# Adaptive-norm block: the feed-forward weights prepared inside the last steps of the attention stage, and eight residual buffers

## Chip, cores and metric

The kernel runs on the eight cores of one Trainium2 chip. Each core computes one of the eight batch rows with its own copy of the weights, and the cores exchange nothing. The time is the device time of the slowest core in microseconds (us). Three runs of the kernel before took 2789.4 to 2794.55 us, with a median of 2793.51.

## The reference

For `x` of shape (8, 4096, 1024) and a condition vector `c` per row:

```python
mod = silu(c) @ wmod -> sa, ca, ga, sb, cb, gb      # ga, gb pushed away from 0 to |.| >= 0.25
h = layernorm(x) * (1 + ca) + sa
x = x + ga * mixer(h)
h = layernorm(x) * (1 + cb) + sb
x = x + gb * ffn(h)

mixer: z = causal_conv4(h @ in_proj_w); value, gate, score = z
       phi = value * theta (4 angles); poly(value) * cos/sin(phi), weighted by exp(score) * decay
       running sums over tokens, divided by the running weight, RMS-normalized, @ W_re / W_im
       y * silu(gate) @ out_proj_w
ffn:   two linear layers 1024 -> 4096 -> 1024, each with rmsnorm, an 8-bit rounding of the input
       by its row maximum, and weights rounded to -1, 0, 1 by the mean of |w| over the whole matrix;
       an exact gelu in between
```

The mean of |w| is taken over the whole matrix, so no entry of a feed-forward matrix can be rounded before the whole matrix has been read once.

## The kernel before

The program of a core has three stages.

**Setup** computes the modulation rows and loads the mixer's weights.

**Stage A, the mixer**, works on tiles of 512 tokens (`NT` = 8 tiles), and in each tile on 8 groups of 128 channels, so there are `NG` = 64 group steps. All five engines run the same loop over `g` (from -3 to `NG` + 4, lines 509, 678, 834 and 975), each with its own part of a step, written out in order; semaphores tie them together. It is a software pipeline. In step `g` TensorE projects the inputs of group `g+3` (`ap_z`, `ap_zg`), ScalarE evaluates sines of group `g+1` (`aa_sincos`) and squares of group `g` (`aa_sq`), VectorE does the convolution of `g+2` (`av_conv`), the weighting, scan and sums of `g` (`av_scan`) and the gate product of `g-1` (`av_yg`). GpSimd copies the halo of `g+3` and the scan carry of `g` (`ag_halo`, `ag_carry`). After the eight groups of a tile, its tail runs in steps 0 to 4 of the following tile: the norm (`av_sarg`, `aa_s`), the gate factors in steps 1 and 2 (`ap_sr`, `av_u`), and in steps 3 and 4 the output projection and the residual add (`ap_o`, `av_res`), in eight quarters `q` of 128 tokens x 512 channels. The last tile has its tail in steps 64 to 68, where no group is left.

A residual quarter is loaded from `x` into `xr`, added in place from PSUM, and stored to `xmid` in HBM. There are two `xr` buffers, so the load of quarter `q` waits until quarter `q-2` is stored (`a_xload`, line 432). Loads and stores are all issued by SP, in the order load q, store q-1.

**Between the stages** the feed-forward weights are prepared: 32 chunks of 1 MB, 16 of w1 and 16 of w2, go through two staging buffers `wst` (`wq_sync`). ScalarE casts a chunk to bf16 (`wq_scalar`), VectorE sums its absolute values (`wqv_reduce`). When all 16 chunks of w1 are summed, TensorE adds over the partitions (`wq_tensor`) and VectorE derives the scale (`wqv_scale`); it then rounds each w1 chunk in three passes (`wqv_w1`) while the w2 chunks arrive. After all, ScalarE scales the w2 chunks (L1095), and VectorE rounds them and multiplies with `gb` (`wqv_w2`).

**Stage B, the feed-forward**, works on 32 units of 128 tokens. Per unit: layer norm and quantization on VectorE (`bv_stats`, `bv_ln`, `bv_q1`), a DMA transpose, four times 16 matmuls of the first layer (`bp_w1`, L1451), bias add on VectorE (`bv_gin`), gelu on ScalarE (`ba_gelu`), maximum and quantization, a second transpose and 64 matmuls of the second layer (`bp_w2`, L1466).

## Time and profile before

The profiled execution took 2790.67 us; its slowest core (core 3) has a span of 2788.8 us from its first to its last instruction, and a mean granted TensorE clock of 0.871.

| engine | busy us | share of the span |
|---|---|---|
| TensorE (PE) | 2114.9 | 76% |
| VectorE (DVE) | 2058.6 | 74% |
| ScalarE (ACT) | 1559.8 | 56% |
| GpSimd (POOL) | 504.5 | 18% |

These are averages over stages with different limits. The attention stage fills the span from some 180 us to 1669 us, the weight preparation the time to 1824 us, and from 1901 us on TensorE runs the feed-forward with hardly a gap. Of all cores the spans lie between 2764.1 and 2788.8 us.

### The profile page before, as it was taken

The numbers are of one execution on the slowest core, as the hardware profiler recorded it, in microseconds if no ns is written. First come the engines' busy times: TensorE is split into PE (matmuls) and PEld (weight loads), VectorE is DVE, ScalarE is ACT, GpSimd is POOL, SyncE is SP. The second block draws the span as 40 slices with busy tenths as digits, with TensorE's granted clock in tenths as the row PEclk, the third lists the DMA queues.
The fourth block names the chain that finished last, engine by engine and source line by source line (L and its number), as shares of the span: only waits on it lengthen the run. The fifth ranks groups of instructions, "written<-read, shape, count | busy, mean of one in ns | idle before, by whom it ended". The sixth has DMA issues, their size and how long they took to land.

```text
span 2788.8 us, 30727 instructions; the slowest of 8 cores (2764.1 to 2788.8 us)
## 1 busy us (share of the span) xinstructions
PE 2114.9 (76%) x8490; PEld 911.5 (33%) x8490; DVE 2058.6 (74%) x2345; ACT 1559.8 (56%) x1678; POOL 504.5 (18%) x1242
## 2 busy tenths in 40 slices
PE   5937678676787877878868650018999999999998
PEld 0212333233333333333323220003444444444443
DVE  0248798897888978889789724987777777777773
ACT  0048897786887878868688503454333333333331
POOL 0000100000100000000000000014444444444441
PEclk9868898898898988989979775558999999999999
DMA  9810011102111011111200118712433333334342
GB/s 253 271 45 16 12 47 57 58 20 65 46 46 66 23 64 43 38 55 41 69 8 23 61 53 268 241 49 54 94 79 93 80 92 79 94 77 99 72 91 57
DMA packets 221383, 216.12 MB, mean 77 GB/s; under 512 B 172904, under 2 KB 173033, under 8 KB 216990
## 3 DMA queue, kind: packets, MB, share of 16 engines
q1 hardware_dynamic: 218158, 202.76, 25.5%
q0 software_dynamic: 3056, 11.40, 1.8%
q8 instruction: 70, 1.15, 0.2%
q14 instruction: 99, 0.81, 0.1%
HBM read 144.19 MB, written 33.57 MB: 64 GB/s over the span
## 4 chain that ended last, share of the span: by engine, by line
PE 43%; DVE 19%; ACT 13%; DMA 9%; DVEq 6%; issue 5%; SPq 2%; ACTq 2%; POOLq 0%; POOL 0%
PE psO L1466 16%; PE psH L1451 15%; DVE So L638 5%; DMA xmid<-xr 4%; DVE phi L593 3%; DVE SC L626 2%; ACT phi L785 2%; DVE cv L604 2%; DMA wst<-w1T 2%; PE psR L284 2%; PE psZg L906 2%; ACT SC L777 2%; DMA xr<-x 2%; PE psQ L938 2%; DVEq L615 2%
## 5 line engine op out<-in xcount | busy, mean ns | idle before, releaser
L1451 PE MATMUL psH<-w1q,q1f 128*128 128x512 bf16 x2048 | 453.3, 382 | 62.2 <-ACTq L1427 34.5
L1466 PE MATMUL psO<-w2q,q2f 128*128 128x512 bf16 x2048 | 450.2, 381 | 7.0 <-DMA q2f<-q2h 7.0
L1425 ACT ACTIVATE h_act<-psH 128x1024 bf16<-128x1024 f32 x128 | 131.1, 1024 | 534.5 <-DVEq L1347 529.4
L1451 PEld LDWEIGHTS psH<-w1q,q1f 128*128 128x128 bf16 x2048 | 201.4, 98 | 308.8 <-issue 71.2
L638 DVE TENSOR_TENSOR_SCAN So<-mask,psm 128x2063 bf16<-128x2063 bf16 x64 | 285.3, 4458 | 13.6 <-issue 13.4
L1466 PEld LDWEIGHTS psO<-w2q,q2f 128*128 128x128 bf16 x2048 | 201.2, 98 | 251.0 <-issue 11.4
L906 PE MATMUL psZg<-zg,dg 128*128 128x512 f32 x512 | 251.2, 635 | 12.8 <-POOLq L494 12.8
L490 POOL COPY zv<-halo 128x3 f32<-128x3 f32 x64 | 20.3, 317 | 1289.4 <-ACT zg L757 1289.4
L938 PE MATMUL psQ<-sq,gs_sb 128*32 128x512 bf16 x512 | 159.7, 468 | 104.3 <-ACT sq L803 104.3
L772 ACT ACTIVATE SC<-phi 128x2048 bf16<-128x2048 f32 x64 | 122.3, 1911 | 151.5 <-DVE phi L593 150.6
L1343 DVE SCALAR_TENSOR_TENSOR psH<-psH,cB,b1B 128x1024 f32<-128x1024 f32 x128 | 165.2, 1290 | 36.2 <-PE psH L1451 27.5
L593 DVE SCALAR_TENSOR_TENSOR phi<-cv,th_sb,phi 128x512 f32<-128x512 f32 x256 | 174.8, 743 | 1.9 <-issue 1.9
L1351 DVE TENSOR_REDUCE cB<-h_act 128x1 f32<-128x1024 bf16 x128 | 156.1, 1220 | 24.1 <-issue 24.1
L785 ACT ACTIVATE phi<-cv,th_sb 128x512 int32<-128x512 f32 x256 | 162.9, 709 | 0.0
L626 DVE TENSOR_TENSOR SC<-SC,g_bf 128x4096 bf16<-128x4096 bf16 x64 | 146.7, 2292 | 15.3 <-issue 15.3
L604 DVE SCALAR_TENSOR_TENSOR cv<-zv,wcv_sb,cv 128x512 f32<-128x512 f32 x192 | 143.9, 749 | 16.7 <-POOLq L494 6.8
L928 PE MATMUL psYa<-SC,bd_sb 128*128 128x256 bf16 x512 | 87.3, 328 | 85.2 <-DVE SC L642 85.2
L906 PEld LDWEIGHTS psZg<-zg,dg 128*128 128x128 f32 x512 | 98.4, 203 | 148.4 <-issue 148.4
L1428 ACT ACTIVATE junk<-h_act 128x1024 bf16<-128x1024 bf16 x128 | 135.3, 1057 | 13.1 <-issue 0.4
L1174 POOL TENSOR_SCALAR cB<-cB 128x1 f32<-128x1 f32 x192 | 133.8, 697 | 33.3 <-issue 33.3
L887 PE MATMUL psZv<-hbf,win 128*128 128x512 bf16 x512 | 128.0, 395 | 12.7 <-ACT cs L740 12.7
L965 PE MATMUL psX<-wout,gate 128*128 128x512 bf16 x512 | 120.7, 390 | 14.2 <-DVE xr L672 13.2
(180 smaller groups left out, 3382.2 us busy)
## 6 DMA issues: line engine op xcount, KB each, us to landing
wmh<-wmod SPq DMA_DIRECT2D x16, 1536.0 KB, 24.1
x_sb<-x SPq DMA_DIRECT2D x32, 512.0 KB, 6.6
dg<-gdiag SPq DMA_DIRECT2D x64, 256.0 KB, 2.8
xr<-x SPq DMA_DIRECT2D x64, 256.0 KB, 3.4
xmid<-xr SPq DMA_DIRECT2D x64, 256.0 KB, 3.5
wst<-w1T SPq DMA_DIRECT2D x16, 1024.0 KB, 6.0
wst<-w2T SPq DMA_DIRECT2D x16, 1024.0 KB, 6.0
x_sb<-xmid SPq DMA_DIRECT2D x32, 512.0 KB, 3.2
```

Source lines behind the costliest of these rows:

```text
L593: i = e.scalar_tensor_tensor(out=phi[:, m * T:(m + 1) * T], in0=cv_sb[b][:], scalar=col(th_sb, oc * 4 + m), in1=phi[:, m * T:(m + 1) * T]. ...
L604: e.scalar_tensor_tensor(out=two(cv_sb[b][:]), in0=dei(zv_sb[b][:, d:d + T]), scalar=wcv_sb[:, oc * 4 + d:oc * 4 + d + 1], in1=two(cv_sb[b ...
L626: e.tensor_tensor(out=sc, in0=sc, in1=g_bf[b][:].unsqueeze(1).broadcast_to([128, 8, T]), op=ALU.mult)
L638: e.tensor_tensor_scan(out=So[b][:, 0:8 * SL - 1], data0=mask[:, 1:8 * SL], data1=psm[:, 1:8 * SL], initial=0.0, op0=ALU.mult, op1=ALU.add)
L785: i = e.activation(out=phi[:, m * T:(m + 1) * T].bitcast(I32), in_=cv_sb[b][:], func=AF.Copy, scale=col(th_sb, oc * 4 + m))
L906: i = e.matmul(psZg[:], dg_sb[G % 2][:, d * 128:(d + 1) * 128], zg_sb[G % 2][:, d:d + T], start=(d == 0), stop=(d == 3))
L938: i = e.matmul(psQ[0:K, :], gs_sb[:, oc * K:(oc + 1) * K], sq[:, k * T:(k + 1) * T], start=(oc == 0 and k == 0), stop=(oc == 7 and k == 7))
L1343: e.scalar_tensor_tensor(out=slot(u, p), in0=slot(u, p), scalar=col(cB[u % 4], 13), in1=b1B[:, p * D:(p + 1) * D], op0=ALU.mult, op1=ALU.add)
L1351: e.reduce_max(out=col(cB[u % 4], 28 + p), in_=h_act[:, p * D:(p + 1) * D], axis=AX, apply_absolute_value=True)
L1428: e.activation(out=junk[:], in_=h_act[:, p * D:(p + 1) * D], func=AF.Square, accum_out=col(cB[u % 4], 20 + p))
L1451: i = e.matmul(ph, q1f[:, fc * 128:(fc + 1) * 128], w1q[:, fc * FF + n0:fc * FF + n0 + 512], start=(fc == 0), stop=(fc == 7))
L1466: i = e.matmul(ph, q2f[:, fc * 128:(fc + 1) * 128], w2q[:, fc * D + nn * 512:fc * D + (nn + 1) * 512], start=(fc == 0), stop=(fc == 31))
```

## The change

- The feed-forward chunks 0 to 26 are loaded, cast and summed inside steps 61 to 68 of stage A: 3, 4, 3, 4, 4, 3, 3 and 3 chunks at the end of each step on ScalarE and VectorE (`wq_range`, `wq_castf`, `wqv_piece`). Their loads are issued by GpSimd's queue in the same steps, after its carry copy, in place of SP's queue. w1 is rounded as soon as its scale is there. The small matmul that sums over partitions for w1 comes in TensorE's step 65.
- Chunks 27 to 31 are loaded by SP at the start of stage B, two ahead of the first unit's loads and three behind; VectorE does the first layer norm and quantization between chunk 28 and chunk 29.
- The scaling and rounding of w2 is spread over the first unit of stage B: four chunks ahead of each of its four gelus on ScalarE, four behind each bias add on VectorE.
- Memory is laid out anew, so that the regions written by the early chunks hold only what is read no more: most buffers of stage A become parts of two tiles `E0` and `E1`, and `wst` shares its memory with `h_act` and `q2h`.
- Eight `xr` buffers with a semaphore each. The eight loads of a tile are issued by SP in step 1 of its tail, the stores in steps 3 and 4 as before.
- In GpSimd's step the carry copy comes ahead of the halo copy.

```diff
@@ -126,18 +126,28 @@
         wo_mul = sem("wo_mul")
         d_x = [sem(f"d_x{s}") for s in range(4)]
 
+        win_bf = [sb(f"win{i}", (128, TOT), BF16, S1) for i in range(8)]
+        E0 = sb("E0", (128, 2048 + 2 * 2048 + 2 * 1032 + 2048 + 2048), F32, S1)
+        E1 = sb("E1", (128, 11296), F32, S1)
+        gs_sb = sb("gs_sb", (128, 8 * K), BF16, S1)
+        bd_sb = sb("bd_sb", (128, 8 * 128), BF16, S1)
+        wout_bf = [sb(f"wout{i}", (128, D), BF16, S1) for i in range(8)]
+
+        def part(t, w0, n, p=128, dtype=F32):
+            v = t[0:p, w0:w0 + n]
+            return v if dtype == F32 else v.bitcast(dtype)
+
...
@@ -296,31 +306,31 @@
 
         with contextlib.ExitStack() as SA:
 
+            phi = part(E0, 0, 2048)
+            SC = [part(E0, 2048 + 2048 * i, 2048, dtype=BF16) for i in range(2)]
+            So = [part(E0, 6144 + 1032 * i, 1032, dtype=BF16) for i in range(2)]
+            h_bf = [part(E0, 8208 + 256 * i, 256, dtype=BF16) for i in range(8)]
+            xn_bf = [part(E0, 10256 + 512 * i, 512, dtype=BF16) for i in range(4)]
+            sq = part(E1, 0, 2048, dtype=BF16)
+            psm = part(E1, 2048, 1032, dtype=BF16)
+            mask = part(E1, 3080, 1032, dtype=BF16)
...
@@ -427,17 +439,14 @@
 
             def a_xload(e, t, q):
                 rows, cols = half(t, q)
-                n = 8 * t + q
-                if n >= 2:
-                    e.wait_ge(d_st[q % 2], 16 * (n // 2))
-                e.dma_start(out=xr[q % 2][:], in_=ap["x"][rows, cols]) \
-                    .then_inc(d_xr[q % 2], 16)
+                if t:
+                    e.wait_ge(d_st[q], 16 * t)
+                e.dma_start(out=xr[q][:], in_=ap["x"][rows, cols]).then_inc(d_xr[q], 16)
 
             def a_store(e, t, q):
                 rows, cols = half(t, q)
                 e.wait_ge(v_res, 8 * t + q + 1)
-                e.dma_start(out=xmid[rows, cols], in_=xr[q % 2][:]) \
-                    .then_inc(d_st[q % 2], 16)
+                e.dma_start(out=xmid[rows, cols], in_=xr[q][:]).then_inc(d_st[q], 16)
 
             def a_diag(e, G):
@@ -470,13 +479,12 @@
                             .then_inc(d_tw, 16)
                     if 2 <= g + 3 < NG:
                         a_diag(e, g + 3)
+                    if oc == 1 and 1 <= t <= NT:
+                        for q in range(8):
+                            a_xload(e, t - 1, q)
                     if oc in (3, 4) and 1 <= t <= NT:
                         for q in range(4 * (oc - 3), 4 * (oc - 2)):
-                            a_xload(e, t - 1, q)
-                            if q:
-                                a_store(e, t - 1, q - 1)
-                        if oc == 4:
-                            a_store(e, t - 1, 7)
+                            a_store(e, t - 1, q)
 
 
             def ag_halo(e, G):
@@ -504,11 +512,13 @@
 
             def a_gpsimd(e):
                 e.wait_ge(pre_v, 1)
-                for g in range(-3, NG):
+                for g in range(-3, NG + 5):
+                    if 0 <= g < NG:
+                        ag_carry(e, g)
                     if g + 3 < NG:
                         ag_halo(e, g + 3)
-                    if g >= 0:
-                        ag_carry(e, g)
+                    for c in wq_range(g):
+                        wq_load(e, c)
 
 
             def rsqrt_chain(e, y, x, nh, tmp):
@@ -666,10 +676,9 @@
                                 op=ALU.mult).then_inc(v_u, 1)
 
             def av_res(e, t, q):
-                n = 8 * t + q
-                e.wait_ge(d_xr[q % 2], 16 * (n // 2 + 1))
-                e.wait_ge(p_op, n + 1)
-                e.tensor_tensor(out=xr[q % 2][:], in0=xr[q % 2][:], in1=psX[q % 2][:],
+                e.wait_ge(d_xr[q], 16 * (t + 1))
+                e.wait_ge(p_op, 8 * t + q + 1)
+                e.tensor_tensor(out=xr[q][:], in0=xr[q][:], in1=psX[q % 2][:],
                                 op=ALU.add).then_inc(v_res, 1)
 
             def a_vector(e):
@@ -708,6 +717,8 @@
                     if tail and oc in (3, 4):
                         for q in range(4 * (oc - 3) + 2, 4 * (oc - 3) + 4):
                             av_res(e, t - 1, q)
+                    for c in wq_range(g):
+                        wqv_piece(e, c)
 
 
             def aa_stat(e, t, s):
@@ -849,6 +860,8 @@
                         aa_dd(e, t + 1)
                     if 0 <= g < NG:
                         aa_sq(e, g)
+                    for c in wq_range(g):
+                        wq_castf(e, c)
 
 
             def ap_t(e, t):
@@ -996,11 +1009,19 @@
                             ap_o(e, t - 1, q + 1)
                         if half_ == 0 and g + 3 < NG:
                             ap_zg(e, g + 3)
+                    if 15 in wq_range(g):
+                        e.wait_ge(a_zv, NG)
+                        wq_psum(e, 0)
 
         S1.close()
         with contextlib.ExitStack() as SB:
 
             w1q = sb("w1q", (128, 8 * FF), BF16, SB)
+            sb("w1pad", (128, 144), F32, SB)
+            wstT = sb("wstT", (128, 4096), F32, SB)
+            wst = [wstT[:, 2048 * i:2048 * (i + 1)] for i in range(2)]
+            h_act = wstT[:, 0:2048].bitcast(BF16)
+            q2h = wstT[:, 2048:4096].bitcast(F16)
             w2q = sb("w2q", (128, 32 * D), BF16, SB)
             WGT = ((w1q, "w1T"), (w2q, "w2T"))
             xs = x_sb
@@ -1012,14 +1033,8 @@
             b2gbB = sb("b2gbB", (128, D), F32, SB)
             gb_bf = sb("gb_bf", (128, D), BF16, SB)
             b1B = sb("b1B", (128, FF), BF16, SB)
-            ones_f = sb("onesf", (128, 128), F32, SB)
             psY = SB.enter_context(nc.psum_tensor("psH", [128, 3 * D], F32))
-            qc = sb("qc", (128, 32), F32, SB)
             cB = [sb(f"cB{i}", (128, 32), F32, SB) for i in range(4)]
-            with contextlib.ExitStack() as SQ:
-                wst = [sb(f"wst{i}", (128, 2048), F32, SQ) for i in range(2)]
-            h_act = sb("h_act", (128, FF), BF16, SB)
-            q2h = sb("q2h", (128, FF), F16, SB)
...
@@ -1069,34 +1086,69 @@
             def wq_piece(c):
                 return WGT[c // 16][0][:, (c % 16) * 2048:(c % 16 + 1) * 2048]
 
-            def wq_sync(e):
-                e.wait_ge(v_res, 8 * NT)
-                e.wait_ge(d_st[0], 64 * NT)
-                e.wait_ge(d_st[1], 64 * NT)
-                e.wait_ge(g_car, NG)
-                for c in range(32):
-                    if c >= 2:
-                        e.wait_ge(wq_cast, c - 1)
-                        e.wait_ge(wq_red, c - 1)
-                    dst = wst[c % 2][:]
-                    if c >= 16:
-                        dst = dst.rearrange("p (a n) -> p a n", a=2)
-                    e.dma_start(out=dst, in_=wq_src(c)).then_inc(d_wst[c % 2], 16)
-
-            def wq_scalar(e):
-                e.wait_ge(v_res, 8 * NT)
-                for c in range(32):
+            def wq_arrived(e, c):
+                if c >= REST:
+                    e.wait_ge(d_wse[c % 2], 16 * ((c - REST) // 2 + 1))
+                else:
                     e.wait_ge(d_wst[c % 2], 16 * (c // 2 + 1))
-                    e.activation(out=wq_piece(c), in_=wst[c % 2][:], func=AF.Copy) \
-                        .then_inc(wq_cast, 1)
-                e.wait_ge(wq_sc, 2)
-                e.drain()
-                for c in range(16, 32):
-                    e.activation(out=wq_piece(c), in_=wq_piece(c), func=AF.Copy,
-                                 scale=col(smallc, 3), bias=192.0).then_inc(wq_mag, 1)
+
+            def wq_load(e, c):
+                if c == 0:
+                    e.wait_ge(p_zg, NG)
+                if c >= 2:
+                    e.wait_ge(wq_cast, c - 1)
+                    e.wait_ge(wq_red, c - 1)
+                dst = wst[c % 2][:]
+                if c >= 16:
+                    dst = dst.rearrange("p (a n) -> p a n", a=2)
+                arr = (d_wse if c >= REST else d_wst)[c % 2]
+                e.dma_start(out=dst, in_=wq_src(c)).then_inc(arr, 16)
+
+            def wq_castf(e, c):
+                wq_arrived(e, c)
+                if c == 0:
+                    e.wait_ge(p_zg, NG)
+                if c == 8:
+                    e.wait_ge(a_sc, NG)
+                if c == 10:
+                    e.wait_ge(p_w, NG)
+                    e.wait_ge(g_car, NG)
+                if c == 27:
+                    e.wait_ge(p_op, 8 * NT)
+                e.activation(out=wq_piece(c), in_=wst[c % 2][:], func=AF.Copy) \
+                    .then_inc(wq_cast, 1)
+
+            def wq_mags(e, c):
+                e.activation(out=wq_piece(c), in_=wq_piece(c), func=AF.Copy,
+                             scale=col(smallc, 3), bias=192.0).then_inc(wq_mag, 1)
+
+            def wq_range(g):
+
+                k = g - (NG - 3)
+                done = (0, 3, 7, 10, 14, 18, 21, 24, 27)
+                if 0 <= k < 8:
+                    return range(done[k], done[k + 1])
+                return range(0)
+
+            def wqv_piece(e, c):
+                wqv_reduce(e, c)
+                if c == 15:
+                    wqv_scale(e, 0)
+                if c >= 16:
+                    wqv_w1(e, c - 16)
+                if c == 31:
+                    e.drain().then_inc(wq_done, 1)
+                    wqv_scale(e, 1)
+
+            def wq_psum(e, wi):
+                e.wait_ge(d_ones, 16)
+                e.wait_ge(wq_red, 16 * (wi + 1))
+                e.matmul(psO[:, wi * 16:(wi + 1) * 16], ones_f[:],
+                         qc[:, wi * 16:(wi + 1) * 16], start=True, stop=True) \
+                    .then_inc(wq_sum, 1)
 
             def wqv_reduce(e, c):
-                e.wait_ge(d_wst[c % 2], 16 * (c // 2 + 1))
+                wq_arrived(e, c)
                 e.tensor_reduce(out=col(qc, c), in_=wst[c % 2][:], axis=AX, op=ALU.add,
                                 apply_absolute_value=True).then_inc(wq_red, 1)
 
...
@@ -1269,8 +1298,15 @@
                                       in_=q2h[:].bitcast(BF16)).then_inc(d_t2, 16)
 
             def b_sync(e):
+                for c in range(27, 29):
+                    wq_load(e, c)
+                e.wait_ge(v_res, 8 * NT)
+                for q in range(8):
+                    e.wait_ge(d_st[q], 16 * NT)
                 for u in range(min(NXS, NU)):
                     b_load(e, u)
+                for c in range(29, 32):
+                    wq_load(e, c)
                 b_t1(e, 0)
                 for i in range(NU + 1):
                     if i + 1 < NU:
@@ -1382,11 +1418,14 @@
                     .then_inc(v_out, 1)
 
             def b_vector(e):
-                e.wait_ge(d_b1, 96)
+                wqv_piece(e, 27)
+                wqv_piece(e, 28)
+                e.wait_ge(d_b1, 80)
                 bv_stats(e, 0)
                 bv_ln(e, 0)
                 bv_q1(e, 0)
-                wq_vector2(e)
+                for c in range(29, 32):
+                    wqv_piece(e, c)
                 for i in range(NU + 1):
                     nxt = i + 1 < NU
                     if i >= 2:
@@ -1395,14 +1434,27 @@
                         bv_stats(e, i + 1)
                     if i < NU:
                         bv_gin(e, i, 0)
+                    if i == 0:
+                        for c in range(16, 20):
+                            wqv_w2(e, c)
                     if nxt:
                         bv_ln(e, i + 1)
                     if i < NU:
                         bv_gin(e, i, 1)
+                        if i == 0:
+                            for c in range(20, 24):
+                                wqv_w2(e, c)
                         bv_max(e, i, 0)
                         bv_gin(e, i, 2)
+                        if i == 0:
+                            for c in range(24, 28):
+                                wqv_w2(e, c)
                         bv_max(e, i, 1)
                         bv_gin(e, i, 3)
+                        if i == 0:
+                            for c in range(28, 32):
+                                w2last = wqv_w2(e, c)
+                            w2last.then_inc(wq_done, 1)
                         bv_max(e, i, 2)
                     if nxt:
                         bv_q1(e, i + 1)
@@ -1430,9 +1482,19 @@
                 e.drain().then_inc(a_sq2, 1)
 
             def b_scalar(e):
+                for c in range(27, 30):
+                    wq_castf(e, c)
                 ba_sq1(e, 0)
+                for c in range(30, 32):
+                    wq_castf(e, c)
+                e.wait_ge(wq_cast, 32)
+                e.wait_ge(wq_red, 32)
+                e.wait_ge(wq_sc, 2)
                 for i in range(NU + 1):
                     for p in range(4):
+                        if i == 0:
+                            for c in range(16 + 4 * p, 20 + 4 * p):
+                                wq_mags(e, c)
                         if i < NU:
                             ba_gelu(e, i, p)
                         if p == 2 and i + 1 < NU:
@@ -1488,7 +1550,6 @@
                     setup_sync(e)
                     prep_sync(e)
                     a_sync(e)
-                    wq_sync(e)
                     b_sync(e)
 
...
```

## Rows read from the trace of the kernel before

**Rows 1.** Busy time by stretch: window, length, PE, PEld, DVE, ACT, POOL, granted clock, DMA, GB/s.

```profile
180.00:1584.00 1404.00, 1065.84 (x3978) 460.47 (x3979) 1160.10 (x1197) 1109.55 (x1133) 104.31 (x380) 0.87 0.14 44
1672.30:1750.00 77.70, 0.00 (x0) 0.00 (x0) 36.39 (x16) 30.55 (x16) 3.16 (x6) 0.50 0.81 263
1750.00:1824.20 74.20, 1.16 (x4) 1.00 (x4) 69.36 (x73) 30.62 (x17) 0.00 (x0) 0.50 0.71 245
```

**Rows 2.** Waits, 220 to 1600 us: waiting line, releaser, total us, times, longest.

```profile
DVE xr L672 <- DMA xr<-x: 58.1, 22, 4.5
DVE cs L556 <- ACT cs L740: 43.5, 7, 6.3
DVE xr L672 <- PE psX L965: 14.8, 12, 2.0
ACT SC L772 <- DVE phi L593: 148.0, 41, 11.8
```

**Rows 3.** Order of time, first and last tile tail: start, length, instruction, idle before.

```profile
457.31 3.62 PE L965 MATMUL psX<-wout,gate 128*128 128x512 bf16 x16
465.85 0.69 DVE L672 TENSOR_TENSOR xr<-xr,psX 128x512 f32<-128x512 f32 x1 [4.51 <-DMA xr<-x]
...
1531.20 3.61 PE L965 MATMUL psX<-wout,gate 128*128 128x512 bf16 x16 [0.71 <-DVE xr L672]
...
1541.17 0.69 DVE L672 TENSOR_TENSOR xr<-xr,psX 128x512 f32<-128x512 f32 x1 [3.33 <-DMA xr<-x]
```

**Rows 4.** Order of time, ScalarE and SP around the fifth tail.

```profile
1144.93 0.85 SPq L433 DMA_DIRECT2D xr<-x  x2
...
1188.29 1.91 ACT L772 ACTIVATE SC<-phi 128x2048 bf16<-128x2048 f32 x1 [2.27 <-DVE phi L593]
```

**Rows 5.** Order of time, steps 61 to 63.

```profile
1582.23 1.24 POOL L499 COPY car<-So 128x8 bf16<-128x8 bf16 x1 [23.60 <-DVEq L641]
...
1585.77 2.73 DVE L593 SCALAR_TENSOR_TENSOR phi<-cv,th_sb,phi 128x512 f32<-128x512 f32 x4
...
1598.60 2.28 DVE L626 TENSOR_TENSOR SC<-SC,g_bf 128x4096 bf16<-128x4096 bf16 x1
...
1608.19 0.68 DVE L650 TENSOR_TENSOR gate<-psYa,gate 128x512 bf16<-128x512 f32 x1
```

**Rows 6.** Order of time, tail of the last tile.

```profile
1620.65 0.69 DVE L665 TENSOR_TENSOR gate<-psX,gate 128x512 bf16<-128x512 f32 x1 [5.31 <-PE psX L955]
...
1637.05 0.69 DVE L672 TENSOR_TENSOR xr<-xr,psX 128x512 f32<-128x512 f32 x1 [3.76 <-PE psX L965]
...
1668.77 0.69 DVE L672 TENSOR_TENSOR xr<-xr,psX 128x512 f32<-128x512 f32 x1 [5.27 <-DMA xr<-x]
```

**Rows 7.** Order of time, one w1 chunk; then DMA issues: count, size, us to landing.

```profile
1756.30 2.28 DVE L1100 TENSOR_REDUCE qc<-wst 128x1 f32<-128x2048 f32 x1
1758.50 0.74 DVE L1120 TENSOR_SCALAR w1q<-w1q,smallc 128x2048 bf16<-128x2048 bf16 x1
...
wst<-w1T SPq DMA_DIRECT2D x16, 1024.0 KB, 6.0
...
b1B<-b POOLq DMA_DIRECT2D x1, 1024.0 KB, 21.3
...
sbB<-rowsd POOLq DMA_DIRECT2D x1, 512.0 KB, 10.1
```

**Rows 8.** Order of time, 1824 to 1901 us; last line from the chain of waits.

```profile
1824.23 0.69 DVE L1306 BATCH_NORM_STATS2 bnst<-x_sb 128x6 f32<-128x512 f32 x1 [0.26 <-issue]
...
1835.53 0.69 DVE L1131 TENSOR_SCALAR w2q<-w2q 128x2048 bf16<-128x2048 bf16 x1 [0.19 <-issue]
...
1859.24 1.72 POOL L1174 TENSOR_SCALAR cB<-cB 128x1 f32<-128x1 f32 x1 [0.17 <-issue]
...
1879.43 0.69 DVE L1306 BATCH_NORM_STATS2 bnst<-x_sb 128x6 f32<-128x512 f32 x1
...
1901.36 16.45 PE psH L1451 x64
```

More of the change, by code:

```diff
@@ L349, in build_nc @@
             d_tw = sem("d_tw")
-            d_xr = [sem("d_xr0"), sem("d_xr1")]
-            d_st = [sem("d_st0"), sem("d_st1")]
+            d_xr = [sem(f"d_xr{i}") for i in range(8)]
+            d_st = [sem(f"d_st{i}") for i in range(8)]
             a_st = sem("a_st")
@@ L1200, in bg_front @@
                 e.wait_ge(v_q1, u + 1)
+                e.wait_ge(wq_sc, 1)
                 e.drain()
@@ L1271, in b_sync @@
             def b_sync(e):
+                for c in range(27, 29):
+                    wq_load(e, c)
+                e.wait_ge(v_res, 8 * NT)
+                for q in range(8):
+                    e.wait_ge(d_st[q], 16 * NT)
                 for u in range(min(NXS, NU)):
                     b_load(e, u)
+                for c in range(29, 32):
+                    wq_load(e, c)
                 b_t1(e, 0)
```

83 lines of the change are left out of this document (26 added, 57 removed).

## The prediction

> **What bounds the kernel now.** I read the busy time by stretch first, then the waits of each engine, then the order of time around the places that the diff touches. In the token tiles VectorE is the engine that nothing can overtake: from 180 to 1584 us it is busy for 1160.10 of 1404 us [rows 1], and of the idle rest by far the largest piece is one wait, the residual add for a reload of `x`: 58.1 us in 22 waits, against 14.8 us in which the same add waits for TensorE [rows 2]. Between the stages stands a stretch with no token work: from 1672.3 to 1750.0 VectorE is busy for 36.39 us and the DMA engines for 0.81 of the time (the weight loads set the pace), from 1750.0 to 1824.2 VectorE itself is busy for 69.36 of 74.2 us [rows 1]. Then the chain of waits goes over to TensorE: from 1901.36 matmuls follow one another to the end [rows 8]. So an edit counts where it lets VectorE go on before 1901.36, and what it does after that counts nothing.
>
> **Residual buffers, tiles 0 to 6.** In the step that adds residual quarters 0 to 3, the third add waits for a load that could only be issued after the first add was stored, and the fourth for a load behind the third. With eight buffers the eight loads of a tile are issued two steps earlier; what is late next is TensorE. Sixteen products take 3.62 us and the fourth add can follow them at once (3.73 us after their start with the semaphore). Before, it comes 8.54 us after it in the first tile and 9.97 us in the last [rows 3], and 9.28, 7.57, 8.75, 8.38 and 8.76 in the five between; the sum over seven is 61.2, less 7 x 3.73 = 26.1, which is 35.1 us. The step with quarters 4 to 7 held the other 14.9 of the 58.1 us; 2 of them come back as a wait for TensorE in the last tile, which leaves 12.9. Together 48 us. The ends are 24 us, if ScalarE takes over half of it, and 58.1 us, if no wait for TensorE comes. ScalarE speaks for the lower end in one step of eight: it starts the sines only 2.27 us after it runs dry there [rows 4], and 4.7 us are taken out. But it idles 148.0 us in 41 such waits and VectorE needs these sines one step later, so I keep 48. The wait of `cs` (43.5 us) [rows 2] stays; it follows ScalarE and TensorE, which move with VectorE. The 64 loads issue at 0.42 us each [rows 4], eight in a row, 3.4 us on SP. Behind them are only the next gate diagonal and then the stores, both due a step of some 18 us later, so I cost that at nothing; if the diagonal were late it would be the 2 MB ahead of it, 8 us at the 263 GB/s of [rows 1], once a tile and still inside the step. GpSimd's carry copy ahead of the halo copy costs nothing either: its scan is done before VectorE's next 6 us of work.
>
> **The weight pieces among the last steps.** From VectorE's 1585.77 [rows 5] I lay out VectorE's queue anew, since each step now ends with "reduce these chunks", and its reduce waits for a load from GpSimd's queue. A reduce is 2.29 us, and a chunk of w1 also has three passes that begin with 0.74 us; together 4.4 us [rows 7]. A pair of 1 MB loads on SP's queue landed 6.0 us after issue (median) [rows 7]; for GpSimd's queue no 1 MB load without crowd is in the trace, the nearest rows are 10.1 us for 512 KB with five others in flight and 21.3 us for 1 MB [rows 7], below it is bounded by SP's 6.0. I take 7, by the likeness of the traffic (two in flight, no other queue), and 5.5 for one alone.
> - Step 61, three chunks: GpSimd issues its first two after its carry copy, which waits for the scan (1582.23 plus 1.9) [rows 5]. First reduce at 1591.7, the third chunk is asked for only then; done 1602.3.
> - Step 62: 12.83 us of token work [rows 5]. No load is ahead, since GpSimd's carry copy stands in front of it, so the four chunks again start cold: 20.7 us. 1635.8.
> - Step 63: 10.3 us, up to the end of the gate product [rows 5], three chunks 17.4 us. 1663.5.
> - Step 64: 1.4 us and four chunks. No carry is left, so loads run ahead: 15.4 us. 1680.3.
> - Step 65: ScalarE reaches the norm only behind its own cast of chunk 13. Norm, table load and four gate products 11.2 us (before, the eight products and the first TensorE products behind them fill 1620.65 to 1637.05 [rows 6]); chunks 14 to 17, the first scale and two w1 chunks 17.5 us. 1709.0. TensorE's small matmul for the scale waits for chunk 15; behind it are the next four gate factors, due 12 us later.
> - Step 66: 5.0 and three chunks 13.2. 1727.2.
> - Steps 67 and 68: four residual adds 7.0 each (2.8 busy; the rest is waiting for products, which take 1.8 us for eight as in [rows 3] and up to twice that at TensorE's lower clock) and three chunks 13.2 each. 1767.6. Here the old tail goes: eight adds ran from 1637.05 to 1669.5 [rows 6].
> - Chunks 27, 28: 8.8. 1776.4. The five broadcasts for the second stage are issued by GpSimd only after the last residual add, about 1761, and the longest takes 21 to 23 us [rows 7]: a new wait of 7.6 to 1784.0.
> - First layer norm of the second stage, which stood alone from 1824.23 to 1835.5 [rows 8]: 11.2. 1795.2. Chunks 29 to 31: 13.2. 1808.4.
> - GpSimd's issues can fall behind VectorE's w1 passes: with such passes running its one-column op took 1.72 us [rows 8]. The two loads ahead hide it in all but the last chunk of a batch; four batches at 0.9 us, 3.6. First weights ready at **1812.0** (1823.1 before).
> - From there, VectorE: wait for the first sixteen products 5.4, then four times 11.0 for w2 (sixteen chunks took from 1835.53 to 1879.43 [rows 8]), and between them the first tile's bias adds, maxima, the second layer norm and its quantization, 14.7, and the transpose 3.3: TensorE starts its unbroken run 67.5 us later, with half a microsecond of semaphores at **1880.0** instead of 1901.36 [rows 8], 21.3 us earlier.
>
> Most of these 21 us come from the residual buffers too: 32.4 us of adds became 14. The weights alone give little. VectorE's reduces and w1 passes are the same in number, its 16 reduces were what hid the DMA, and the interleaving pays back three cold starts, the wait for the broadcasts and a second ScalarE dependency.
>
> **A rule against it.** With VectorE's passes over w2 running, a GpSimd op of one column took 1.72 us [rows 8]. The Trainium skill says in "SBUF — State Buffer", Who interferes with whom, that GpSimd, which writes the descriptors of its own DMAs, is locked out while VectorE runs a two-port pass, and that SP's queue never is. By it each of the loads that meets the three w1 passes is late by them; the row agrees in kind, no row shows a load.
>
> **The sum.** 48 + 21.3 = 69.3 us on this core. It is the one with the longest residual wait (83.9 us over all), another core with the same span waits 78.8, so about 3 us stay with that one: 66. The profiled execution took 2790.67 us (span 2788.8 and 1.9 around it), which gives 2724.7; it lies 2.8 us under the median of the runs, so the median is forecast at **2727.5 us**.
>
> **The rivals.**
> 1. ScalarE takes over in the tiles. For it: 2.27 us of slack in one step [rows 4]. Against: 148.0 us of such slack in all [rows 2]. The 48 become 24 to 30: 2748.
> 2. The queue lock at full size: VectorE's passes hold every load of chunks 16 to 26 for their whole 2.1 us. 11 x 2.1 = 23, less the 3.6 counted: 2747. This is what the rule above would make of it.
> 3. Loads from GpSimd's queue land in about 10 us, as the 512 KB row. Then in the first sixteen chunks, where two buffers give a pace of (landing + 2.8)/2, each costs 1.5 us more, 24, and about 10 in the later ones: 2762.
> 4. **Slower.** The same mechanism further on, and it decides alone: VectorE and ScalarE stand in order behind each landing, now in the middle of the chain of tokens. With landing L the 27 chunks cost 27 x ((L + 2.8)/2 - 4.65) more; at L = 11.4 us that is 66 and the gain is gone, at the 21.3 us of the b1 row it is 200 us: 2930. For it: two of the three POOL rows are at or near the point [rows 7]. Against: they had six transfers in one crowd.
> 5. The loads of `x` don't come early because SP is held by a wait for the old stores. Each store of a tile has a whole tile to finish, so this hardly can be; then only the second part stays, near no change: 2788.
>
> **How the numbers follow.** Forecast (2710 to 2740) 0.55; rivals 1 and 2 0.13 and 0.10; rival 3 0.10; rival 4 0.07; rival 5 0.02; 0.03 for a larger gain, where broadcasts and cold starts hide (to 2700). The range 2703 to 2768 holds the first five of these in the main. A measurement of this kernel tells about 0.2% (5.6 us) from no change. Faster 0.90, same 0.03, slower 0.07.
>
> **What would show it.** Right: residual adds with no wait for DMA, and waits for TensorE under 2 us in the first of the two residual steps; the reduces of step 62 waiting 6 to 7 us for their first load; TensorE's unbroken run from about 1832 (1880 less 48); the last 887 us alike. Wrong: VectorE waiting for ScalarE's sines in the tiles (rival 1); issue-to-landing of GpSimd's weight loads over 10 us (rivals 3, 4); GpSimd's issues longer than 0.6 us beside w1 passes (rival 2); a start of the run before 1815.

## The result and the profile after

The changed kernel takes **2755.7 us** (median of three executions; 2756.44 with a fourth of 3002.7), against 2793.5 for the kernel before in the same session. In some executions of these kernels the cores of one die or of both show a lower clock and take longer, and all times and ratios here leave those out. The ratio, of means, is 0.9871, with a 95% interval of 0.9853 to 0.9889: 36 to 38 us less, where 66 were forecast. In the profiled execution (2755.43 us) the slowest core is again core 3, with a span of 2753.6 us.

The page after. The busy times of the four engines are as before but for GpSimd's (581.0 us against 504.5). The 27 issues of weight loads add 19.0, and the 64 carry copies 59.6: they now start together with VectorE's product of 1.23 us behind the scan (L652) and take 1.23 us each where the median was 0.19. Nothing in the tiles is later by it: run 1 below has the old order and ends them at the same time. The second fence has waits of 220 to 1560 us, with its columns as in [rows 2].

```profile
PE 2110.9 (77%) x8490; PEld 910.4 (33%) x8490; DVE 2058.4 (75%) x2345; ACT 1560.4 (57%) x1678; POOL 581.0 (21%) x1268
```

```profile
PE psQ L951 <- ACT E L814: 107.2, 36, 8.0
ACT E L783 <- DVE E L603: 104.9, 34, 7.4
DVE xr L681 <- PE psX L978: 47.0, 36, 3.6
DVE E L566 <- ACT E L751: 43.0, 7, 6.3
```

The residual add's wait for a load, 58.1 us in [rows 2], is gone, and its wait for TensorE rose from 14.8 to 47.0 us. So 72.9 us of waits at this add became 47.0: 25.9 us gained where 48 were expected. The landmarks agree. VectorE's gate product of group 60, which opens the last steps, ends at 1560.81 instead of 1585.85: **25.0 us** from the tiles.

What TensorE waits for in its turn stands in the order of time around the fifth tail (start, length, instruction, idle before):

```profile
1140.97 1.06 ACT L728 ACTIVATE E<-x_sb 128x1024 bf16<-128x1024 f32 x1
...
1145.73 0.19 ACT L731 ACTIVATION_READ_ACCUMULATOR E<-x_sb 128x1 f32 x1
1146.40 1.91 ACT L811 ACTIVATE E<-E 128x2048 bf16<-128x2048 bf16 x1 [0.49 <-issue]
1148.22 1.89 ACT L814 ACTIVATE E<-E 128x2048 bf16<-128x2048 bf16 x1
1150.26 3.57 PE L951 MATMUL psQ<-E,gs_sb 128*32 128x512 bf16 x8 [5.58 <-ACT E L814]
...
1161.44 3.62 PE L978 MATMUL psX<-wout,gate 128*128 128x512 bf16 x16
1163.43 0.69 DVE L681 TENSOR_TENSOR xr<-xr,psX 128x512 f32<-128x512 f32 x1 [3.63 <-PE psX L978]
1165.16 0.69 DVE L681 TENSOR_TENSOR xr<-xr,psX 128x512 f32<-128x512 f32 x1 [1.04 <-PE psX L978]
...
1166.62 3.62 PE L978 MATMUL psX<-wout,gate 128*128 128x512 bf16 x16
...
1170.34 0.69 DVE L681 TENSOR_TENSOR xr<-xr,psX 128x512 f32<-128x512 f32 x1 [1.04 <-PE psX L978]
```

In the kernel before, the same norm sums and the same first add:

```profile
1161.26 2.60 PE L938 MATMUL psQ<-sq,gs_sb 128*32 128x512 bf16 x8 [2.84 <-ACT sq L803]
...
1173.18 0.69 DVE L672 TENSOR_TENSOR xr<-xr,psX 128x512 f32<-128x512 f32 x1 [1.00 <-PE psX L965]
```

Read it from the first add backwards. VectorE waits 3.63 us for the first output product (1.00 before). The product stands at 1161.44 because TensorE has the norm sums (L951) in front of it, and these waited 5.58 us for ScalarE's squares (L811, L814). The squares stand behind two token statistics of the next tile (L728 and L731, 1140.97 to 1145.92, 5 us). VectorE now arrives earlier, and TensorE's products cannot follow, since an order written out by hand holds them.

Between the tiles and stage B, the waits of VectorE from 1560 to 1800 us, then the order of time at its end, then the DMA issues of 1550 to 1800 us (count, size, median us to landing):

```profile
DVE qc L1152 <- DMA wstT<-w1T: 40.3, 13, 7.0
DVE qc L1152 <- DMA wstT<-w2T: 18.5, 5, 7.5
...
DVE xr L681 <- PE psX L978: 10.6, 4, 3.2
DVE hln L1357 <- POOLq L1220: 4.9, 1, 4.9
```

```profile
1566.58 2.29 DVE L1152 TENSOR_REDUCE qc<-wstT 128x1 f32<-128x2048 f32 x1 [5.77 <-DMA wstT<-w1T]
...
1596.88 2.29 DVE L1152 TENSOR_REDUCE qc<-wstT 128x1 f32<-128x2048 f32 x1 [6.99 <-DMA wstT<-w1T]
...
1756.54 2.29 DVE L1152 TENSOR_REDUCE qc<-wstT 128x1 f32<-128x2048 f32 x1 [7.54 <-DMA wstT<-w2T]
...
1766.88 2.29 DVE L1152 TENSOR_REDUCE qc<-wstT 128x1 f32<-128x2048 f32 x1 [5.85 <-DMA wstT<-w2T]
1779.16 1.28 DVE L1357 SCALAR_TENSOR_TENSOR hln<-hln,cB,sbB 128x1024 f32<-128x1024 f32 x1 [4.91 <-POOLq L1220]
...
1867.05 16.92 PE L1513 MATMUL psH<-w1q,q1f 128*128 128x512 bf16 x64 [53.50 <-DMA q1f<-q1h]
```

```profile
wstT<-w1T POOLq DMA_DIRECT2D x16, 1024.0 KB, 6.2
wstT<-w2T POOLq DMA_DIRECT2D x11, 1024.0 KB, 6.7
wstT<-w2T SPq DMA_DIRECT2D x5, 1024.0 KB, 14.9
x_sb<-xmid SPq DMA_DIRECT2D x4, 512.0 KB, 21.8
b1B<-b POOLq DMA_DIRECT2D x1, 1024.0 KB, 25.4
```

Here VectorE waits 58.8 us for weight loads. TensorE's unbroken run begins at 1867.05 instead of 1901.36 [rows 8], 34.3 us earlier; from the gate product of group 60 to it the kernel took 315.5 us before and takes 306.2 now: **9.3 us**, where 21.3 were forecast. From there to the end of the span it takes 886.6 us (887.4 before).

### The profile page after: what moved, and what is told of

It reads as the page before. It is cut to its first block, busy times and chain, and to the rows that moved or that the text cites. A ratio compares the mean times of both kernels' runs of the same rounds, so it can differ in the third digit from the quotient of the medians.

```text
span 2753.6 us, 30802 instructions; the slowest of 8 cores (2734.6 to 2753.6 us)
## 1 busy us (share of the span) xinstructions
PE 2110.9 (77%) x8490; PEld 910.4 (33%) x8490; DVE 2058.4 (75%) x2345; ACT 1560.4 (57%) x1678; POOL 581.0 (21%) x1268
## 4 chain that ended last, share of the span: by engine, by line
PE 48%; DVE 20%; ACT 13%; DVEq 6%; issue 6%; DMA 4%; SPq 2%; ACTq 1%; POOLq 0%; POOL 0%
PE psO L1528 16%; PE psH L1513 16%; DVE E L648 5%; DVE E L603 4%; PE psX L978 3%; PE psZg L919 3%; DVE E L636 2%; PE psR L294 2%; PE psQ L951 2%; ACT E L796 2%; DVE E L614 2%; DMA wstT<-w1T 2%; DVEq L625 2%; PE psZv L900 2%; ACT E L814 2%
## 5 line engine op out<-in xcount | busy, mean ns | idle before, releaser
L1477 ACT ACTIVATE wstT<-psH 128x1024 bf16<-128x1024 f32 x128 | 131.1, 1024 | 553.4 <-DVEq L1383 548.8
L648 DVE TENSOR_TENSOR_SCAN E<-E 128x2063 bf16<-128x2063 bf16 x64 | 285.3, 4458 | 13.6 <-issue 13.4
L919 PE MATMUL psZg<-E 128*128 128x512 f32 x512 | 249.7, 632 | 12.8 <-POOLq L502 12.8
L951 PE MATMUL psQ<-E,gs_sb 128*32 128x512 bf16 x512 | 157.9, 464 | 107.2 <-ACT E L814 107.2
L603 DVE SCALAR_TENSOR_TENSOR E<-E,th_sb 128x512 f32<-128x512 f32 x256 | 174.8, 744 | 1.9 <-issue 1.9
L1387 DVE TENSOR_REDUCE cB<-wstT 128x1 f32<-128x1024 bf16 x128 | 156.0, 1220 | 23.5 <-issue 23.5
L796 ACT ACTIVATE E<-E,th_sb 128x512 int32<-128x512 f32 x256 | 162.9, 709 | 0.0
L636 DVE TENSOR_TENSOR E<-E 128x4096 bf16<-128x4096 bf16 x64 | 146.7, 2292 | 15.3 <-issue 15.3
L614 DVE SCALAR_TENSOR_TENSOR E<-E,wcv_sb 128x512 f32<-128x512 f32 x192 | 144.1, 750 | 16.8 <-POOLq L502 6.9
L1480 ACT ACTIVATE junk<-wstT 128x1024 bf16<-128x1024 bf16 x128 | 135.2, 1057 | 13.4 <-issue 0.8
```

What stands on the lines that cost most here:

```text
L603: i = e.scalar_tensor_tensor(out=phi[:, m * T:(m + 1) * T], in0=cv_sb[b][:], scalar=col(th_sb, oc * 4 + m), in1=phi[:, m * T:(m + 1) * T]. ...
L614: e.scalar_tensor_tensor(out=two(cv_sb[b][:]), in0=dei(zv_sb[b][:, d:d + T]), scalar=wcv_sb[:, oc * 4 + d:oc * 4 + d + 1], in1=two(cv_sb[b ...
L636: e.tensor_tensor(out=sc, in0=sc, in1=g_bf[b][:].unsqueeze(1).broadcast_to([128, 8, T]), op=ALU.mult)
L648: e.tensor_tensor_scan(out=So[b][:, 0:8 * SL - 1], data0=mask[:, 1:8 * SL], data1=psm[:, 1:8 * SL], initial=0.0, op0=ALU.mult, op1=ALU.add)
L796: i = e.activation(out=phi[:, m * T:(m + 1) * T].bitcast(I32), in_=cv_sb[b][:], func=AF.Copy, scale=col(th_sb, oc * 4 + m))
L919: i = e.matmul(psZg[:], dg_sb[G % 2][:, d * 128:(d + 1) * 128], zg_sb[G % 2][:, d:d + T], start=(d == 0), stop=(d == 3))
```

## The experiments

Each ratio stands against the kernel before on the same chip, which took 2788.8 us beside runs 1 to 4, 2790.5 beside runs 5 to 8 and 2793.9 beside runs 9 and 10; the times in the table are medians, the ratios are of means. "Run at" is where TensorE's unbroken run begins on the profiled, slowest core.

| kernel | time us | ratio to before (95%) | run at |
|---|---|---|---|
| before | 2793.5 | 1 | 1901.4 |
| changed | 2755.7 | 0.9871 (0.9853 to 0.9889) | 1867.1 |
| 1: buffers alone | 2754.1 | 0.9873 (0.9843 to 0.9903) | 1865.6 |
| 2: weights alone | 2791.7 | 1.001 (0.9999 to 1.002) | 1904.4 |
| 3: changed, statistics late | 2714.4 | 0.9732 (0.9716 to 0.9749) | 1826.7 |
| 4: changed, products first | 2717.1, two executions | 0.9742 (0.9716 to 0.9768) | 1829.0 |
| 5: changed, no crowd | 2747.7 | 0.985 (0.9836 to 0.9864) | 1861.9 |
| 6: changed, loads by SP | 2731.9 | 0.982 (0.9768 to 0.9871) | 1840.9 |
| 7: 3 and 4 together | 2716.8 | 0.9747 (0.9731 to 0.9763) | 1827.0 |
| 8: before, buffers and statistics | 2713.3 | 0.9722 (0.9708 to 0.9736) | 1823.1 |
| 9: 3, 5 and 6 together | 2685.8 | 0.9613 (0.9598 to 0.9627) | 1799.3 |
| 10: 2 with loads by SP | 2775.3, one execution | 0.993 | 1887.6 |

Of the four executions of run 6, one took 2765.6 us and the other three 2728.6 to 2733.0, hence its wide interval.

### 1 and 2: each part alone

Run 1 is the kernel before with this alone:

```diff
-            xr = [... for i in range(2)]
+            xr = [... for i in range(8)]
...
+                    if oc == 1 and 1 <= t <= NT:
+                        for q in range(8):
+                            a_xload(e, t - 1, q)
```

Run 2 is the changed kernel with this part put back to two buffers and the old order of loads and stores.

> The kernel before with the eight residual buffers alone: loads of x in step 1 of the tail, weights prepared between the stages as before. Theory A (the residual buffers are the gain, the interleaved weights bring nothing or cost): the tiles give the 25 us seen in the changed kernel, the last tile's tail another 15 to 19 us (32.4 us of adds become 14 to 17), so 2747 to 2756 us, equal to or faster than the changed kernel at 2756. Rival B (the weights inside the last steps bring 10 us or more of the 37): 2765 us or more.

> The changed kernel with two residual buffers and the old order of their loads and stores. Theory A: nothing is gained in the tiles, and in steps 67 and 68 VectorE waits for x again, now with weight loads beside it: within 10 us of the kernel before, 2785 to 2805 us. Rival B: 2765 to 2780 us.

Buffers alone: 2754.1 us; weights alone: 2791.7. The waits of the residual add from 220 to 1550 us with the buffers alone, then from 220 to 1530 with the weights alone:

```profile
DVE xr L667 <- PE psX L960: 41.5, 37, 2.4
```

```profile
DVE xr L686 <- DMA xr<-x: 41.0, 17, 4.6
DVE xr L686 <- PE psX L983: 14.9, 12, 2.0
```

The whole measured gain comes from the eight buffers, in both stretches. Run 1's gate product of group 60 ends at 1560.74 (1560.81 in the changed kernel), and from there to TensorE's run it takes 304.9 us (306.2, and 315.5 before); the eight adds of its last tile run from 1611.75 to 1625.55, 13.8 us where they took 32.4 before. The interleaved weights, the largest part of the diff, bring nothing in this form. And 41.5 us of waits for a product stand in the tiles with the buffers alone, against 47.0 in the changed kernel, so they too come from the buffers.

### 3, 4 and 7: what holds the products

Run 3, in ScalarE's step:

```diff
-                    if oc in (2, 3) and 0 <= t and t + 1 < NT:
-                        aa_stat(e, t + 1, 2 * (oc - 2))
-                        aa_stat(e, t + 1, 2 * (oc - 2) + 1)
                     if oc == 6 and t + 1 < NT:
                         aa_dd(e, t + 1)
                     if 0 <= g < NG:
                         aa_sq(e, g)
+                    if oc in (2, 3) and 0 <= t and t + 1 < NT:
+                        aa_stat(e, t + 1, 2 * (oc - 2))
+                        aa_stat(e, t + 1, 2 * (oc - 2) + 1)
```

Run 4, in TensorE's step (the first two products go no more behind the norm sums and projections):

```diff
                     tail = 1 <= t <= NT
+                    if tail and oc in (3, 4):
+                        ap_o(e, t - 1, 4 * (oc - 3))
+                        ap_o(e, t - 1, 4 * (oc - 3) + 1)
                     if 0 <= g - 1 < NG:
                         ap_w(e, g - 1)
```

> The changed kernel with ScalarE's two token statistics of steps 2 and 3 behind the squares of the step, not ahead of them. Theory A (with the loads of x gone the first residual product is late because TensorE's queue waits for the squares, and behind them come the norm sums, the gate convolution and the projection): squares end 4.4 us earlier in steps 2 and 3, the first residual add of the first residual step waits for TensorE under 1 us where it waited 3.6, and the time is 5 to 20 us less, 2737 to 2751 us. Rival C (TensorE is late by its own amount of work in these steps, whatever released it): within 4 us of 2756.

> The changed kernel with the first two output products of a residual step at the head of TensorE's step, ahead of the work that waits for the squares. Theory A: the first pair of adds of each residual step finds its products ready; of the 47 us that the adds wait for TensorE in the tiles under 20 stay; 2730 to 2742 us. Rival C: the 3.6 us of products ahead make the norm sums and the gate convolution later by as much, and the time stays within 4 us of 2756.

> The changed kernel with both orders of the two earlier experiments: ScalarE's token statistics behind the squares in steps 2 and 3, and the first two output products of each residual step at the head of TensorE's step. Each alone took the wait of the residual adds for TensorE from 47 us to 2 to 3 us and the time to 2715 and 2717. Theory (both free the same wait): 2708 to 2718, ratio 0.970 to 0.974. Rival (each also took off something else, in TensorE's norm sums or in the last tail, and they add): 2680 to 2700, ratio 0.961 to 0.968.

2714.4, 2717.1 and 2716.8 us. Waits from 220 to 1560 us in run 3, then in run 4:

```profile
ACT E L783 <- DVE E L603: 120.9, 36, 9.8
...
PE psQ L951 <- ACT E L814: 43.3, 20, 3.1
...
DVE xr L681 <- PE psX L978: 3.2, 8, 1.2
```

```profile
PE psQ L951 <- ACT E L814: 66.9, 31, 8.0
...
DVE E L624 <- ACT E L801: 24.4, 9, 7.8
...
DVE xr L681 <- PE psX L978: 1.8, 6, 0.4
```

The mechanism is confirmed from two sides: it is enough to put the squares ahead of the statistics or the products ahead of the norm sums. Both gave more than I had expected (2737 to 2751 and 2730 to 2742): I had still discounted part of the 47.0 us for the next limit, but 43.8 of them went and the run began 40.3 us earlier, so no other limit is close behind run 3's order. Together they bring no more than one of them, as the first theory of run 7 said: both free the same wait. They do not free it at the same price, though. With the products first VectorE waits 24.4 us in nine steps for ScalarE's polynomial term (L801; 22.6 in run 7, 1.0 in run 3), and the gate product of group 60 ends 36.2 us earlier than in the changed kernel in run 4 and 38.0 in run 7, where run 3 has 42.4; from there to TensorE's run they are 4 us shorter than run 3, which no run here explains. ScalarE idles more for VectorE in run 3 (120.9 us, 117.6 of them in its tiles) than in the changed kernel (104.9), so it is not short of time; it is what stands ahead of what in its queue.

### 8: do the weights bring something once the products no longer wait?

The same move of `aa_stat` in the kernel of run 1, with the weights prepared after the last tile as before.

> The kernel before with eight residual buffers and ScalarE's token statistics behind the squares in steps 2 and 3; the weights stay where they were, loaded, cast and summed after the last tile. Theory (the weight pieces among the last steps bring next to nothing in any order of the tiles; the changed kernel with the same statistics took 2715): 2711 to 2722, ratio 0.972 to 0.976. Rival (the pieces were worth something once the products no longer wait, since ScalarE and TensorE then go ahead and leave VectorE gaps that the pieces fill): 2728 to 2745, ratio 0.978 to 0.984.

2713.3 us (ratio 0.9722), against 2714.4 (0.9732) with the interleaved weights. Still nothing; the rival falls.

### 5, 6 and 10: the last steps and the crowd

Run 5 spreads the transfers at the start of stage B:

```diff
-                for u in range(min(NXS, NU)):
-                    b_load(e, u)
+                b_load(e, 0)
                 for c in range(29, 32):
                     wq_load(e, c)
+                for u in range(1, min(NXS, NU)):
+                    b_load(e, u)
```

and issues the `b1B` broadcast in the first unit's `bg_front` instead of ahead of it. Run 6 takes the weight loads of the last steps to SP:

```diff
 # a_sync, end of a step
+                    if g == NG - 3:
+                        wq_load(e, 0)
+                        wq_load(e, 1)
+                    for c in wq_range(g):
+                        wq_load(e, c + 2)
 # a_gpsimd
-                    for c in wq_range(g):
-                        wq_load(e, c)
 # b_sync
-                for c in range(27, 29):
-                    wq_load(e, c)
```

The loads of chunks 27 and 28 thereby go out in step 68 too.

> The changed kernel, with the transfers at the start of the second stage spread out: only the first of the four loads of x goes before chunks 27 to 31, the three others behind chunk 31, and the broadcast of b1 is issued in the first tile's bias work instead of with the other four. Theory: in the changed kernel the two weight loads of chunks 27 and 28 shared the DMA engines with nine transfers, and VectorE's two reduces waited 7.5 and 5.9 us for them; without the crowd the waits fall to 2 to 4 us in all and the layer norm follows earlier: TensorE's unbroken run begins 8 to 13 us earlier than in the changed kernel (1867.05), about 1856, time 2744 to 2750, ratio to the kernel before 0.983 to 0.985. Rival: what was waited for is the rate of the DMA engines over the whole stretch, the loads of x that were moved are then late for tiles 1 to 3 or chunks 29 to 31 are; no change, 2754 to 2758, ratio 0.987.

> The changed kernel, with the early weight loads issued by SP instead of GpSimd: loads 0 and 1 at the start of step 61, and the load of chunk c+2 at the end of the step that reduces chunk c, so that two are under way at each step's start, and three more are issued as buffers come free. Theory: the cold starts of steps 61 to 63 (waits of 5.8, 7.0 and 6.2 us for the first load, since GpSimd's carry copy stood in front) and the lengthened issues beside VectorE's passes of w1 go: 15 to 20 us off the stretch before the second stage, time 2736 to 2743, ratio to the kernel before 0.980 to 0.983. Rival: SP issues each step's later loads only at its own place in the step, behind stores that wait for VectorE, so that what is saved at the first chunk is lost at the third and fourth: 2752 to 2760, ratio 0.986 to 0.989.

Run 5 took 2747.7 us. VectorE's waits from 1555 to 1810 us (the other rows of this view are as in the changed kernel) and the DMA issues of 1550 to 1800 us:

```profile
DVE qc L1152 <- DMA wstT<-w1T: 41.2, 13, 7.0
DVE qc L1152 <- DMA wstT<-w2T: 11.2, 6, 3.7
```

```profile
wstT<-w2T SPq DMA_DIRECT2D x5, 1024.0 KB, 7.1
x_sb<-xmid SPq DMA_DIRECT2D x4, 512.0 KB, 8.1
b1B<-b POOLq DMA_DIRECT2D x1, 1024.0 KB, 10.2
```

SP's five weight loads land in 7.1 us instead of 14.9, the waits for w2 fall by 7.3 us and the time by 8.0, inside the 2744 to 2750 expected; chunks 27 and 28 are waited for 4.4 us instead of 13.4. In the changed kernel the DMA engines are busy for 0.99 of the time between 1749 and 1772 us, at 267 GB/s, so what is late there is late by the other transfers. The rival falls: the loads moved away were late for nobody. TensorE's run began only 5.2 us earlier than in the changed kernel, on another core (core 2) than there, where 8 to 13 were expected.

Run 6 took 2728.6 to 2733.0 us in three runs. The same waits:

```profile
DVE qc L1155 <- DMA wstT<-w1T: 19.7, 7, 5.5
DVE qc L1155 <- DMA wstT<-w2T: 15.2, 3, 10.3
...
DVE hln L1358 <- POOLq L1223: 3.2, 1, 3.2
```

The waits for w1 fell from 40.3 to 19.7 us, for w2 from 18.5 to 15.2 and the layer norm's from 4.9 to 3.2: 25.6 in all, and TensorE's run began 26.2 us earlier. The expectation had 15 to 20. The gain comes with two loads that are under way when a step begins: the reduces of steps 61 to 63 begin with a wait of 5.8, 7.0 and 6.2 us in the changed kernel, since GpSimd issues its loads behind its carry copy, and with none in run 6, where the third reduce of these steps waits 3.5 to 5.5 us instead. SP's loads also land sooner here, in 5.7 us (w1) and 5.3 (w2) at the median where GpSimd's took 6.2 and 6.7. How much of the 25.6 is due to each, this run does not tell apart. At chunk 27 the crowd now costs 10.3 us by itself.

> The weight pieces among the last steps with two residual buffers and the old order of loads and stores, as in the second experiment (2793, ratio 1.001), but the early weight loads issued by SP as in the sixth. Theory (that the pieces bring nothing is a matter of who issues their loads, and not of where they stand): 20 to 26 us less than with GpSimd's loads, 2767 to 2773, ratio 0.991 to 0.994. Rival (with two buffers SP stands in front of each load of x for a store, so that the weight loads come late in the last two residual steps and x comes late behind them): 2780 to 2793, ratio 0.996 to 1.001.

Run 10 (run 2 with the same diff as run 6) gives one time, 2775.3 us, 16.4 less than run 2 and 0.7% under the kernel before: between the two expectations. One run is thin, but its TensorE run begins 16.8 us earlier than run 2's, and its reduces wait 31.6 us for loads, against 51.1 in run 2; its adds wait 46.7 us for `x` in the same stretch (from 1500 us on), against 40.3, which is the rival's mechanism at a small size. Runs 6 and 1, both with eight buffers, point the same way: 2731.9 with the interleaved weights, 2754.1 without. So the interleaving was worth something; as changed, it is given back by who issues its loads.

### 9: the three together

> The changed kernel with three edits together: ScalarE's token statistics behind the squares (alone 2715 against 2756), the early weight loads issued by SP (alone 2729 to 2733 in four of its runs' like state, one at 2766), and the transfers at the start of the second stage spread out (alone 2748). Theory: the first acts in tiles 0 to 6, the second among the last steps, the third at chunks 27 and 28, where the second left a wait of 10.3 us; they add: 2714 - 26 - 8 to 10, about 2680, ratio to the kernel before 0.958 to 0.963. Rival: the last steps were already short of something else (ScalarE's casts, TensorE's products, the DMA engines at two loads of 1 MB), so that the second and third give less behind the first: 2690 to 2706, ratio 0.964 to 0.970.

2685.2 to 2687.5 us in four runs, ratio 0.9613: 3.9% under the kernel before and 2.6% under the changed one. The three gains alone are 41.3, 23.8 and 8.0 us, 73.1 in all; together 69.9. Waits of VectorE from 1500 to 1810 us:

```profile
DVE qc L1155 <- DMA wstT<-w1T: 22.6, 7, 6.2
...
DVE qc L1155 <- DMA wstT<-w2T: 9.2, 4, 5.3
```

They add nearly in full, since each acts in another stretch. What is left for loads here is 31.8 us.

## Why the prediction came out as it did

The direction was right, and the time of 2755.7 lies inside the range, but 28 us above the forecast. The two large terms of the sum were mis-sized; a small third, 3 us kept back for another core, did not come: core 3 is the slowest again and its span fell by 35.2 us, the 25.0 and 9.3 below and 0.9 behind them.

**Residual buffers, 48 us forecast, 25.0 measured.** The fourth add does follow its products as said, 3.72 us after their start in the fifth tail (1166.62 to 1170.34). The step that failed is what the subtraction "less 7 x 3.73 = 26.1" takes for granted, that the products still begin where they began against VectorE, and beside it that only 2 us "come back as a wait for TensorE". The products were early only against a late VectorE. With VectorE earlier, the first of four adds waits 3.63 us in the fifth tail, where it waited 1.00, for a product that the norm sums hold back; the second step waits too; and 47.0 us of waits for TensorE stand where 14.8 stood and 2 more were expected. Rival 1 gave this size (24 to 30 us left of the 48, 2748), and half of its reason: ScalarE's queue is indeed where the chain ends. But the "Wrong" sign that I had named for it, VectorE waiting for sines in the tiles, does not show; it is the squares, through TensorE's queue, and ScalarE has idle time (run 3). I had followed the products' length and not what stands ahead of them in TensorE's step.

**The last steps, 21.3 us forecast, 9.3 measured.** The layout of VectorE's queue, moved by the 25.0 us of the tiles, against the trace:

| done | predicted, moved | measured |
|---|---|---|
| step 61 | 1577.3 | 1577.0 |
| step 62 | 1610.8 | 1611.9 |
| step 63 | 1638.5 | 1639.0 |
| step 64 | 1655.3 | 1657.2 |
| step 66 | 1702.2 | 1705.8 |
| step 68 | 1742.6 | 1748.9 |
| chunks 27, 28 and broadcasts | 1759.0 | 1771.3 |
| first weights ready | 1787.0 | 1797.6 |
| TensorE's run | 1855.0 | 1867.05 |

The landing (6.2 and 6.7 us for GpSimd's loads, 7 taken), the cold starts (6.99 us in step 62) and the chunks per step held. Of the 12.0 us missing, 6.3 are lost up to step 68: 1.9 by step 64, 1.7 in steps 65 and 66, and 2.7 in steps 67 and 68, where four residual adds take 8.1 and 7.7 us and not 7.0 (TensorE's granted clock is 0.62 there). In these 4.4 us are waits of 0.70 and 0.85 for the loads of chunks 20 and 26. Against them stands the term of 3.6 for GpSimd's issues beside the w1 passes, which I had put behind chunk 31 and which does not come there: 2.7 net. Another 6.0 stand at chunks 27 and 28: the step "Chunks 27, 28: 8.8" took no crowd, though nine other transfers were due then; I had charged the crowd to the broadcasts alone (7.6), and it also held the loads (14.9 us to landing). Run 5 took 7.3 us of such waits away. The layer norm is 1.8 longer and the loop to the run 1.4 longer.

**What held.** That the 21 us "come from the residual buffers too" and "the weights alone give little": runs 1, 2 and 8 show nothing for them, in this form. Rivals 3 and 4 fell with the landing of 6.2 and 6.7 us, rival 5 with the loads of `x` that no add waits for. Rival 2 is right in kind and far smaller: issues by GpSimd, the first two beside a reduce of VectorE (a load of w1, then one of w2, which is written in another shape) and the last two beside its passes over w1, are

```profile
1631.11 0.53 POOL L1105 DMA_DIRECT2D wstT<-w1T  x1 [7.04 <-DVE qc L1152]
...
1670.73 0.71 POOL L1105 DMA_DIRECT2D wstT<-w2T  x1 [12.35 <-DVE qc L1152]
...
1680.27 1.01 POOL L1105 DMA_DIRECT2D wstT<-w2T  x1 [6.63 <-DVE qc L1152]
1684.65 1.02 POOL L1105 DMA_DIRECT2D wstT<-w2T  x1 [3.38 <-DVE qc L1152]
```

A load of w2 is issued in 0.71 us with VectorE reducing and in 1.02 with its passes over w1 beside it: 0.3 us a load on nine loads, 2.8 us in all, where the rival had 2.1 each. The sign that I had named, issues over 0.6 us beside such passes, would not have told: a load of w2 takes 0.71 without them. And the reduces wait for only two of these nine loads (chunks 20 and 26), so 0.6 us of it can have reached VectorE. The Trainium skill's rule in "SBUF — State Buffer", Who interferes with whom, that a VectorE reduce never takes the port pair shared with GpSimd and a two-port pass does, agrees with these two levels; an issue was longer by less than one pass (0.69 to 0.74 us) here. The same page advises, in "Summary: rules for kernel authors", to issue from ScalarE's or SP's queue a transfer that is to run under VectorE's fast passes. Run 6 used SP's queue and gained 23.8 us, of which at most 2.8 us can be the lengthened issues; the waits at the start of steps 61 to 63, which went, are beside no such pass.

## What to carry to other kernels

When a wait goes, ask of what is late next not how long it lasts but what stands ahead of it in its own engine's queue, and follow that chain to its end: here an add waited for a product, that for norm sums, those for squares, and those for two statistics that nobody needed yet, and moving three lines brought 41 us, where the eight buffers had brought 38 and the layout for the early weights nothing. A load that must be early belongs on a queue that has nothing to wait for ahead of it, with the next one under way before the step begins; and the transfers that a new stage opens with should be counted together, since each of them is late by the others.

## What was unexpected of the hardware

A 1 MB load landed in 14.9 us (median of five) with nine other transfers around it and in 7.1 us when four of those came later: the loads that VectorE waited for were as late as the ones that nobody needed. GpSimd's issue of a load of w2 took 0.71 us beside a reduce and 1.02 beside VectorE's passes. And its carry copy of 128 x 8 elements took 1.23 us where it started with VectorE's product of two SBUF operands (also 1.23 us), and 0.19 at the median in the order of before.
